# A one-core perceiver layer on Trainium2: all low convolution weights split on VectorE, low products issued last, and a new order of the last attention tiles, projections, routing and dispatch

## What was changed

- `conv_lo` is made in six parts on VectorE; before, parts 4 and 5 were made on GpSimd. ScalarE makes the high parts of the convolution's weights sooner. The addition of the output bias to the residual goes behind `sums(3)` on VectorE.
- In the fills, in `project` and in the first expert block (`hidden_first`), the products that need the operand which is split last are issued last, with the wait for it just ahead of them. The number of matmuls stays as it was.
- The order of the last attention tiles, projections, gate, counts and dispatch is new on TensorE, VectorE and ScalarE. `finish` no longer holds the layernorm, which becomes `variance`, a root on ScalarE, and `norm_by_root` in separate places; `choose` is cut in three (`take_logits`, `choose`, `after_choice`), and one instruction makes both one-hot rows. `dispatch(n, 0)` waits only for the first expert's row of `spread`.
- On VectorE `take_xT(0, 0)` comes ahead of `place_rest()`, and the whole low split of the second block's first weights behind `take_xT(1, 1)`.

```diff
             split_ahead(0, range(2, 3))
             take(piece("conv", 0, 2))
             take(piece("conv", 0, 3))
-            exponentials(4)
             split_ahead(0, range(3, KT))
-            take(piece("conv", 1, 0))
-            take(piece("conv", 1, 1))
-            exponentials(5)
-            copy_prT(4)
-            take(piece("conv", 1, 2))
-            take(piece("conv", 1, 3))
             def root(n):
...
                     .then_inc(root_ready, 1)
-            copy_prT(2 * NT - 3)
-            exponentials(2 * NT - 2)
-            split_ahead(1, range(2))
+            take(piece("conv", 1, 0))
+            exponentials(4)
+            take(piece("conv", 1, 1))
+            take(piece("conv", 1, 2))
+            exponentials(5)
+            copy_prT(4)
+            take(piece("conv", 1, 3))
+            split_ahead(1, range(1))
+            exponentials(6)
+            copy_prT(5)
+            copy_prT(6)
             copy_cT(2, 0)
-            copy_prT(2 * NT - 2)
-            exponentials(2 * NT - 1)
+            exponentials(7)
             root(1)
+            copy_prT(7)
             copy_cT(2, 1)
-            copy_prT(2 * NT - 1)
+            split_ahead(1, range(1, 2))
             root(2)
             copy_cT(2, 2)
+            root(3)
+            copy_cT(2, 3)
             act.wait_ge(o_psum, 4 * NT)
             split_ahead(1, range(2, KT))
-            root(3)
-            copy_cT(2, 3)
             for n in range(NT):
                 exp_logits(n)
...
                 nc.gpsimd.memset(o_lo[0][:, :, :, side:side + 1].bitcast(F32), 0.0).then_inc(pads_ready, 1)
             for m in range(2 * NT):
                 if m == 2:
-                    for i in range(4, 6):
-                        pool.wait_ge(conv_high, i + 1)
-                        tap, ks, tiles = conv_half(i)
-                        nc.gpsimd.tensor_tensor(conv_lo[:, tiles, :], conv[:, tiles, :],
-                                                conv_hi[tap][:, ks, :].bitcast(F32), ALU.subtract) \
-                            .then_inc(pool_low, 1)
...
                 ins.then_inc(dve_step, 1)
                 dve.wait_ge(dve_step, step[0])
-            def norm(n, by_scalar=False):
+            def variance(n):
+                link(nc.vector.bn_stats(st[:, n, :], x_res[:, n, :]))
+                nc.vector.bn_aggr(mv[:, n, :], st[:, n, :]).then_inc(var_ready, 1)
+            def norm_by_root(n):
+                dve.wait_ge(root_ready, n)
+                link(nc.vector.reciprocal(rstd[:, n:n + 1], sd[:, n:n + 1]))
+                nc.vector.tensor_scalar(cn[:, n, :], x_res[:, n, :], mv[:, n, 0:1], rstd[:, n:n + 1],
+                                        ALU.subtract, ALU.mult).then_inc(normed, 1)
...
                 nc.vector.tensor_tensor(x_res[:, n, :], pb[(len(FILLS) + n) % 2][:, :], x_res[:, n, :], ALU.add) \
                     .then_inc(out_taken, 1)
                 dve.wait_ge(out_taken, n + 1)
-                norm(n, by_scalar=n > 0)
             every = expert_row[:, :]
-            def choose(n):
+            def take_logits(n):
                 dve.wait_ge(lg_psum, n + 1)
                 nc.vector.tensor_copy(lgc[:, n, :], LG).then_inc(lg_taken, 1)
+            def choose(n):
                 dve.wait_ge(lg_taken, n + 1)
                 link(nc.vector.max(top[:, n, :], lgc[:, n, :]))
-                nc.vector.tensor_scalar(lneg[:, n:n + 1], top[:, n, 0:1], -1.0, None, ALU.mult).then_inc(top_ready, 1)
                 link(nc.vector.max_index(topi[:, n, :], top[:, n, :], lgc[:, n, :]))
                 link(nc.vector.tensor_copy(topf[:, n, :], topi[:, n, 0:2]))
-                for c in range(2):
-                    link(nc.vector.tensor_scalar(oh[:, c, n, :], every, topf[:, n, c:c + 1], None, ALU.is_equal))
+                link(nc.vector.tensor_tensor(oh[:, :, n, :], every.unsqueeze(1).to_broadcast([P, 2, E]),
+                                             topf[:, n, :].unsqueeze(2).to_broadcast([P, 2, E]), ALU.is_equal))
                 nc.vector.tensor_tensor(sel[:, n, :], oh[:, 0, n, :], oh[:, 1, n, :], ALU.add).then_inc(sel_ready, 1)
+            def after_choice(n):
+                nc.vector.tensor_scalar(lneg[:, n:n + 1], top[:, n, 0:1], -1.0, None, ALU.mult).then_inc(top_ready, 1)
                 if n + 1 < NT:
                     dve.wait_ge(sel_ready, n + 1)
                     if n == 0:
...
                                                     ALU.add, ALU.mult))
                 for e in range(2):
-                    ins = nc.vector.tensor_scalar(spread_rows[e][:, n, :], slot_row[:, :], rank[:, e:e + 1], None,
-                                                  ALU.is_equal)
-                    if e == 0:
-                        link(ins)
-                ins.then_inc(spread_ready, 1)
-                dve.wait_ge(spread_ready, n + 1)
+                    nc.vector.tensor_scalar(spread_rows[e][:, n, :], slot_row[:, :], rank[:, e:e + 1], None,
+                                            ALU.is_equal).then_inc(spread_ready, 1)
+                dve.wait_ge(spread_ready, 2 * n + 2)
             def place(n):
...
             softmax(0)
             sums(0)
-            add_out_bias(0)
+            low_conv(0)
+            low_conv(1)
+            softmax(1)
+            low_conv(2)
+            sums(1)
+            low_conv(3)
+            dve.wait_ge(rows_zeroed, 16)
+            take_out(0)
+            low_conv(4)
+            low_conv(5)
+            softmax(2)
+            sums(2)
+            take_out(1)
+            softmax(3)
+            sums(3)
+            for n in range(NT):
+                add_out_bias(n)
             dve.wait_ge(slot_row_made, 3)
             link(nc.vector.tensor_copy(slot_row[:, :], slot_row_i))
             link(nc.vector.tensor_copy(over_e, over_e_i))
             link(nc.vector.tensor_copy(over_r, over_r_i))
-            softmax(1)
-            low_conv(0)
-            sums(1)
-            add_out_bias(1)
-            low_conv(1)
-            dve.wait_ge(rows_zeroed, 16)
-            take_out(0)
-            low_conv(2)
-            softmax(2)
-            low_conv(3)
-            sums(2)
-            take_out(1)
-            softmax(3)
-            add_out_bias(2)
-            sums(3)
-            add_out_bias(3)
             take_out(2)
             split_lo_ahead(0, range(2))
             take_out(3)
             softmax(4)
             split_lo_ahead(0, range(2, 3))
             sums(4)
-            split_lo_ahead(0, range(3, KT))
             softmax(5)
             sums(5)
             take_out(4)
             softmax(6)
+            split_lo_ahead(0, range(3, KT))
             sums(6)
+            finish(0)
             take_out(5)
-            finish(0)
+            norm(0)
             softmax(7)
+            finish(1)
             take_out(6)
             sums(7)
-            finish(1)
+            take_logits(0)
+            variance(1)
             choose(0)
-            split_lo_ahead(1, range(1))
+            after_choice(0)
+            norm_by_root(1)
+            finish(2)
+            take_counts(0)
+            variance(2)
+            spread(0)
             take_out(7)
-            finish(2)
+            take_logits(1)
             choose(1)
+            norm_by_root(2)
+            after_choice(1)
             finish(3)
-            take_counts(0)
-            spread(0)
+            variance(3)
+            take_counts(1)
+            norm_by_root(3)
             place(0)
-            take_counts(1)
+            take_logits(2)
+            choose(2)
+            after_choice(2)
             spread(1)
-            choose(2)
             take_counts(2)
             spread(2)
+            take_logits(3)
             choose(3)
             take_counts(3)
             spread(3)
+            take_xT(0, 0)
+            after_choice(3)
             place_rest()
-            take_xT(0, 0)
             take_xT(1, 1)
+            split_lo_ahead(1, range(1))
             split_lo_ahead(1, range(1, KT))
             def take_h(b, u):
...
             def project(n, part, ks=range(KT)):
-                pe.wait_ge(part_low[part], n + 1)
+                pe.wait_ge(part_high[part], n + 1)
                 high, low = pieces(part, n)[:, 0], pieces(part, n)[:, 1]
                 for k in ks:
                     if n == 0 and k % 2 == 0:
...
                     at = KT * part + k
                     mm(Z[n][:, :], high[:, k, :], wl_hi[:, at, :], start=(part == 0 and k == 0), stop=False)
                     mm(Z[n][:, :], high[:, k, :], wl_lo[:, at, :], start=False, stop=False)
-                    ins = mm(Z[n][:, :], low[:, k, :], wl_hi[:, at, :], start=False,
+                pe.wait_ge(part_low[part], n + 1)
+                for k in ks:
+                    ins = mm(Z[n][:, :], low[:, k, :], wl_hi[:, KT * part + k, :], start=False,
                              stop=(part == 2 and k == KT - 1))
                 return ins
...
```

(160 more changed lines are left out.)

## The computation

```python
def attention(x):                       # x: layernorm of the residual, (8, 64, 512)
    q, k, v = split_heads(x @ Wqkv_w.T + Wqkv_b)          # 16 heads of 32
    ctx = causal_attn(q, k, v)                            # first pass, tiles 0 to 3
    conv_out = conv1d(ctx, conv_w, padding=1) + conv_b    # 3 taps, 512 to 512 channels
    ctx2 = causal_attn(split_heads(conv_out), k, v)       # second pass, tiles 4 to 7
    return ctx2 @ out_w.T + out_b

def experts(x):                         # x: layernorm of the residual, (512 tokens, 512)
    probs = softmax(x @ gate_w.T)       # 14 experts
    top2_p, top2_i = top_k(probs, 2)
    w = top2_p / max(top2_p.sum(-1), 1e-10)
    y_e = gelu(x @ w1[e] + b1[e]) @ w2[e] + b2[e]
    return clip(x + w[:, 0] * y_first + w[:, 1] * y_second, -100, 100)
```

## Baseline

| | |
|---|---|
| Median of 3 runs | 448.34 us (447.58 to 449.81) |
| Profiled execution: own time, span | 450.27 us, 448.7 us |
| Mean granted TensorE clock | 0.978 of full speed |
| TensorE busy | 412.6 us, 92% |
| VectorE busy | 328.9 us, 73% |
| ScalarE busy | 212.9 us, 47% |
| GpSimd busy | 66.7 us, 15% |
| Chain that ended last, by engine | PE 76%, DVE 11%, DMA 5%, issue 3%, POOL 2%, ACT 2% |
| Convolution fills | about 150 to 198 us |
| First expert matmul (`hidden(0, 0)`) begins | 248.35 us |
| From 280 us to the end (169 us) | PE busy 156.90 us, DMA share 0.85 |

### Its profile

The page is one execution under the profiler, slowest core; times in us unless marked ns, Lnnn a source line. Parts: engine busy times, 40 slices in busy tenths (PEclk is TensorE's granted clock), DMA queues, the critical chain, the costliest instruction groups (busy, mean ns, idle before and its releaser), DMA issues.

```text
span 448.7 us, 8270 instructions
## 1 busy us (share of the span) xinstructions
PE 412.6 (92%) x3073; PEld 315.4 (70%) x3082; DVE 328.9 (73%) x606; ACT 212.9 (47%) x368; POOL 66.7 (15%) x80
## 2 busy tenths in 40 slices
PE   1999999999999899999768999999999999999990
PEld 1566466689897799984538756788777777788750
DVE  4749787774089944528766995799989898989637
ACT  4245226132247232233426053697788878877200
POOL 2220000000425310211101700000000000000074
PEclk9999999999999899999988999999999999999995
DMA  7999698999921620029033368999999999994353
GB/s 260 399 350 356 224 415 328 406 408 407 409 75 36 235 86 1 3 93 372 9 118 119 144 231 292 364 350 362 393 383 375 376 362 377 357 372 163 135 144 136
DMA packets 50815, 116.96 MB, mean 261 GB/s; under 512 B 3266, under 2 KB 3282, under 8 KB 50784
## 3 DMA queue, kind: packets, MB, share of 16 engines
q1 hardware_dynamic: 38176, 92.28, 56.1%
q10 hardware_dynamic: 10592, 19.41, 11.3%
q0 software_dynamic: 2016, 4.84, 3.6%
HBM read 93.98 MB, written 21.50 MB: 257 GB/s over the span
## 4 chain that ended last, share of the span: by engine, by line
PE 76%; DVE 11%; DMA 5%; issue 3%; POOL 2%; ACT 2%; SPq 0%; DVEq 0%; ACTq 0%; POOLq 0%
PE banks L1927 5%; PE banks L1929 5%; PE banks L1928 5%; PE banks L1958 4%; PE banks L1969 3%; PE banks L1968 3%; PE banks L1967 3%; DMA w<-in_wlT 3%; PE banks L1561 3%; PE banks L1699 3%; PE banks L1777 3%; PE banks L1700 3%; PE banks L1701 3%; PE banks L1563 3%; PE banks L1529 3%
## 5 line engine op out<-in xcount | busy, mean ns | idle before, releaser
L1327 DVE TENSOR_TENSOR w_lo<-w,w_hi 128x1024 fp32r<-128x1024 f32 x48 | 55.4, 1216 | 0.0
L652 ACT ACTIVATE w_hi<-w 128x1024 fp32r<-128x1024 f32 x48 | 47.4, 1096 | 1.6 <-DMA w<-in_w 1.6
L736 ACT ACTIVATE A<-banks,b_sb 128x128 f32<-128x128 f32 x112 | 30.5, 384 | 26.1 <-PE banks L1940 14.7
L1927 PE MATMUL banks<-w_hi,cT_r 128*128 128x512 f32 x100 | 40.1, 401 | 0.6 <-DVE cT_r L1344 0.6
L1929 PE MATMUL banks<-w_hi,cT_r 128*128 128x512 f32 x100 | 39.0, 390 | 0.0
L1928 PE MATMUL banks<-w_lo,cT_r 128*128 128x512 f32 x100 | 39.0, 390 | 0.0
L1701 PE MATMUL banks<-A2r,w_lo 128*128 128x256 f32 x96 | 28.0, 291 | 0.0
L841 POOL TENSOR_TENSOR A<-A,hrec 128x1024 f32<-128x1024 f32 x8 | 17.0, 2129 | 70.0 <-DVE hrec L1167 70.0
L889 POOL DMA_DIRECT2D b_sb<-in_b1T x12 | 6.5, 543 | 138.6 <-ACT A L736 131.7
L1561 PE MATMUL banks<-w_lo,A2r 128*128 128x512 f32 x52 | 22.6, 434 | 2.2 <-DVE A2r L1025 2.1
L1927 PEld LDWEIGHTS banks<-w_hi,cT_r 128*128 128x128 f32 x100 | 18.8, 188 | 4.4 <-DVE cT_r L1344 0.9
(11 more groups left out here) (342 smaller groups left out, 1082.5 us busy)
## 6 DMA issues: line engine op xcount, KB each, us to landing
w<-in_w SPq DMA_DIRECT2D x24, 2048.0 KB, 10.1
rows_dram<-A ACTq DMA_DIRECT2D x1, 14592.0 KB, 45.9
A<-in_ctxT SPq DMA_DIRECT2D x8, 1024.0 KB, 10.8
A<-in_ctx SPq DMA_DIRECT2D x8, 1024.0 KB, 9.5
w<-in_w SPq DMA_DIRECT2D x5, 1024.0 KB, 5.4
rows_dram<-A ACTq DMA_DIRECT2D x13, 256.0 KB, 7.1
w<-in_wlT SPq DMA_DIRECT2D x3, 1024.0 KB, 15.0
wqkv<-in_wqkvT SPq DMA_DIRECT2D x1, 3072.0 KB, 16.1
```

The lines of the kernel that those rows point to most:

```text
L652: nc.scalar.activation(w1_hi[:, u, k * F:(k + 1) * F], w1[:, u, k * F:(k + 1) * F], ACT.Copy).then_inc(hi_ready, 1)
L736: ins = nc.scalar.activation(hT[:, u, f, :], HT[f // 4][:, tile(f % 4)], ACT.Gelu, bias=b1_sb[:, u, f:f + 1])
L1327: nc.vector.tensor_tensor(w1_lo[:, u, part], w1[:, u, part], w1_hi[:, u, part].bitcast(F32), ALU.subtract).then_inc(lo_ready, 1)
L1927: mm(HP[u][c][:, :], xr[:, 0, u, k, :], high[:, at], start=(i == 0), stop=False)
```

## Expected

TensorE was taken to bound the kernel where the change acts. Convolution 2, routing's idle time 4 and clock 1, less 1 for late weights, made 6 us, so 442.5 us, range 437.5 to 448.0 us.

## On the chip

Faster: a run takes 2.4% less time than it did.

The changed kernel takes 438.02 us (median of 4 runs, 436.73 to 438.18) against 448.45 us before (447.58 to 449.81). The ratio is 0.9763, with a 95% interval of 0.9738 to 0.9788: 10.4 us faster, 2.4% by the ratio. The profiled execution took 438.12 us, its span is 436.5 us. The profiled execution of before was 1.8 us above its median, so the two spans differ by 12.2 us.

What follows compares the result with a forecast made beforehand.

Steps and rivals of the forecast that it cites:

- Routing: 210 to 250 us, last projections, routing and dispatch: under half of TensorE's 9.2 us idle time comes back, 4 us.
- Convolution: First convolution fill no longer stalls on GpSimd or VectorE: 2 us of 3.4 us lost from 150 to 170 us.
- Clock: Low granted clock of 0.83 over 220 to 240 us loses about 2.5 us; 1 us comes back.
- Behind routing: At a DMA share of 0.85, about 1 us of the earlier start is lost to weights arriving no sooner.
- The strongest other side: New VectorE order makes TensorE wait before convolution and second expert block, clock falls: about 452 us; slower by over 0.5%: 0.09.

Runs made afterwards that it cites:

- The convolution's part alone: Kernel before plus low convolution parts all on VectorE, low products last, output bias later; projections and q, k, v fills as before: 446.15 us, ratio 0.9939.
- the early part alone: Kernel before plus only the part of the change ahead of the second attention pass, routing as before: 445.19 us, ratio 0.9919.

## Looking back

### Why the prediction was right in its direction and range, and what it mis-sized

The forecast was 442.5 us, a gain of 6 us; the gain was 10.4 us, to 438.0 us. That is 0.5 us inside the range of 437.5 to 448.0 us, so that the range held it is in part luck.

**Main cause.** About 6 of the 10.4 us come from the new order of the last attention tiles, projections, routing and dispatch. The kernel before with only the part ahead of the second attention pass gained 3.6 us (ratio 0.9919); with routing's shorter instructions added in the old order the ratio was 0.9901, 0.8 us more and inside the error; the whole change has 0.9763. So the order is worth about 1.4% or 6 us (an estimate of 4.6 to 7.8 us from the two intervals). The piece of it that was singled out is TensorE's order at the end of routing: with `counts(2)` and `counts(3)` back behind the dispatch matmuls (and `gate_logits(3)` with them), the changed kernel lost 2.8 us (0.9826). VectorE makes the choice of a tile, TensorE turns it into a count with a few matmuls of 0.17 us, and VectorE can't go on without it; the count stood behind 8 to 24 matmuls of a dispatch that nobody was waiting for yet. The Trainium skill says in "TensorE: Matmul & The Clock Gate", The mechanism, that matmuls are "strict FIFO, no reordering"; the trace agrees, with a count whose operand was ready at 232.3 us starting at 235.13 us. The other 3.4 us of the order's gain were not taken apart by a run. The profiles suggest two pieces: ScalarE's root of tile 3 stood behind two weight copies (VectorE waited 1.43 us for it, now 0.36), and the first counts and rows were taken before the last projection ended instead of after it.

**Routing, forecast at 4 us of idle time and 1 us of clock, less 1 us lost behind it.** This is the term that was mis-sized: all that was changed from the second attention pass on was worth 7.0 us at the end (0.9919 to 0.9763), not 4. The argument was that VectorE is busy 29.4 of 40 us there and its steps wait for each other through small matmuls, so less than half of TensorE's idle time could come back. The busy share was right, and the conclusion did not follow: it took those waits as given. VectorE's own waits behind the last projection, 1.43, 1.66 and 1.02 us in the kernel before, were caused by the order on ScalarE and TensorE, and are 0.36 us, none and 0.35 us after.

**TensorE's longest stall was not the lever.** Moving the taking of the first counts ahead of the last residual in the kernel before cut its stall of 3.72 us to 0.54 us, and the time stayed (448.84 against 448.75 us, ratio 1.0007). New waits of 1.42 and 0.62 us came later, and a fall of the clock. What counts is the length of the chain through both engines, not where its slack shows.

**Convolution, forecast at 2 us of the 3.4 us lost there to a stall of TensorE and a low clock.** The convolution's part alone gave 2.7 us (0.9939, so 1.5 to 3.9 us). The stall of 1.62 us went and the clock of 0.91 became 1.00, as forecast. The wait behind the stall was read wrongly: TensorE did not wait for low weight parts of GpSimd (ended 148.0 us) or VectorE (ended 149.05 us), but for the first pass's output on VectorE (`take_out(1)`, ended 152.1 us). GpSimd's part in it was indirect. While it made its two parts, until 148.0 us, VectorE's last low part took 2.53 us instead of 1.21, and the output stood behind that; this is about 1.3 of the 1.62 us. With the two parts back on GpSimd the changed kernel took 438.05 us, the same, because ScalarE makes the high parts sooner there and GpSimd is done at 143.4 us, when VectorE has no low part to make. Issuing the low products last let TensorE start only 0.4 us ahead of the end of that output, in the kernel with the convolution's part alone.

**Left out of the sum.** The projections and the q, k, v fills were not counted. Together with the convolution's part they start the second pass 5.4 us earlier, 2.1 us more than the convolution's part alone; of those 2.1 us about 0.9 reach the end in the medians, which is not clear of the noise.

**Clock, forecast at 1 us in routing.** The kernel before shows the low clock once at the convolution and twice in routing, the kernel after once in all until the experts begin; eight projection matmuls take 5.3 us at it instead of 3.7, so one fall less is up to 1.6 us. Over all runs the mean granted clock was 0.981 before (25 runs) and 0.988 after (4 runs). From these means and the spans I estimate that at most about 3 of the 10.4 us came through the clock, at the convolution and in routing together; the falls moved with the order, so no run tells the two apart. The clock also took something back: with the early part alone, routing at the old order had three such falls instead of two, one of them on `out_project(2)` (5.37 instead of 3.67 us), and a start 5.4 us earlier was 3.7 us earlier at the experts.

**Behind routing, forecast at 1 us lost to weights that arrive no sooner.** The size was near, since 14.0 us at the first expert matmul became 12.2 us at the end of the profiled executions, but it was not the weights: in neither profile does TensorE wait for a DMA behind routing. It waited 2.00 us for VectorE where it had not waited before. VectorE takes the hidden row only behind the placement, the second token copy, four weight splits, one of which had been done early before, and the small instructions that make the experts' shares.

**The strongest other side** was a VectorE that makes TensorE wait before the convolution and before the second block of experts, and a low clock behind that. The first did not happen: VectorE was busy 17.97 us of 130 to 150 us, against 19.01 us before, of which it had been held up by GpSimd for 2.9 us (two low parts of 2.80 and 2.53 us instead of 1.21). The second did, with the 2.00 us just named; it took back part of the gain, and the clock stayed at 1.00 behind it.

### What to carry to other kernels

Where two engines hand tiny results back and forth, follow the chain through both: list what the "other" engine waits for, and put the small instructions it needs ahead of the bulk work in the first engine's queue. A long stall of the busiest engine is worth nothing by itself until the chain behind it is shorter, and one run that moves only that stall shows it. Split a change by stage before believing in any single part of it; here the move of two weight parts to another engine was worth nothing once the parts that they are made from came sooner, and the order was worth most.

### What the runs showed of the hardware that was not expected

An earlier start went with more falls of the clock further on: the same routing order, begun 5.4 us sooner, met the low clock three times (0.66 granted in each of three stretches of 5 us) instead of twice. With the counts put back behind the dispatches, a wait of 1.6 us on TensorE was followed by 24 matmuls in 4.55 us instead of 2.92 us. So a small stall on TensorE in a thinly filled stage may cost about its own length once more in the work that follows it. That the stall was the cause is not shown: the place of a fall differs between kernels that take the same time. In the changed kernel it fell on the last projection, at 215 to 221 us, and with the two weight parts back on GpSimd at 240 to 250 us (0.90 and 0.76 granted in two stretches of 5 us), at 438.02 and 438.05 us.

GpSimd and VectorE held each other up. In the kernel before, two of VectorE's four low weight parts, a difference of two operands in SBUF, met an instruction of GpSimd that was already running, and took 2.80 and 2.53 us where the other two took 1.22 and 1.21; each ended 1.1 us after GpSimd's. In the same time VectorE's instructions on scores in PSUM (lines 1158 and 1159) took their usual 1.22 us beside GpSimd. The other way round, GpSimd's two parts took 5.65 us where VectorE had just begun a low part, and 4.72 us where VectorE made none.
